# Weights ahead of the adjacency, and the row sums of batch 0 by ScalarE, in a fused two-layer graph kernel

**Profiler page.** The page is one execution under the profiler, slowest core; times in us unless marked ns, Lnnn a source line. Parts: engine busy times, 40 slices in busy tenths (PEclk is TensorE's granted clock), DMA queues, the critical chain, the costliest instruction groups (busy, mean ns, idle before and its releaser), DMA issues.

```text
span 746.9 us, 12411 instructions
## 1 busy us (share of the span) xinstructions
PE 708.1 (95%) x4216; PEld 621.5 (83%) x4216; DVE 462.7 (62%) x1122; ACT 473.9 (63%) x858; POOL 462.6 (62%) x423
## 2 busy tenths in 40 slices
PE   2995999999999999999999999999999999999996
PEld 2885798888978889798988889888888989888796
DVE  5777566666766656675666657667566664635432
ACT  4545776676665777667676766766766676655442
POOL 4765666576675666757666675756667665653342
PEclk9999999999999999999999999999999999999999
DMA  9964566344652465425663246534554245110111
GB/s 247 221 151 95 120 142 169 85 100 116 153 141 58 114 177 135 123 46 142 142 169 86 69 119 159 136 85 112 146 143 115 60 99 147 57 29 1 29 29 28
DMA packets 99518, 83.92 MB, mean 112 GB/s; under 512 B 8576, under 2 KB 91776, under 8 KB 99456
## 3 DMA queue, kind: packets, MB, share of 16 engines
q1 hardware_dynamic: 96768, 81.56, 44.9%
q10 hardware_dynamic: 2688, 1.57, 0.8%
HBM read 74.71 MB, written 8.39 MB: 111 GB/s over the span
## 4 chain that ended last, share of the span: by engine, by line
PE 73%; DVE 10%; ACT 6%; issue 5%; POOL 1%; DVEq 0%; ACTq 0%; POOLq 0%
PE att L772 7%; PE att L774 7%; PE att L773 7%; PE bank_s L774 6%; PE bank_s L772 6%; PE bank_s L773 6%; PE bank_t L772 6%; PE agg L772 6%; PE agg L773 6%; PE agg L774 6%; PE bank_t L774 5%; PE bank_t L773 5%; ACT nat L437 2%; DVE a_t L582 2%; DVE pf L751 2%
## 5 line engine op out<-in xcount | busy, mean ns | idle before, releaser
L405 POOL TENSOR_TENSOR lo<-pf,hi 128x512 fp32r<-128x512 f32 x128 | 165.7, 1295 | 203.9 <-ACT hi L541 203.9
L342 POOL TENSOR_TENSOR lo<-a_t,hi 128x512 fp32r<-128x512 f32 x128 | 166.0, 1298 | 20.3 <-ACT hi L443 18.6
L772 PE MATMUL att<-v_hi,hi 128*128 128x258 f32 x512 | 144.9, 283 | 3.2 <-DVE xs L656 3.2
L751 DVE TENSOR_TENSOR pf<-bank_s,a_t 128x512 f32<-128x512 f32 x118 | 81.3, 689 | 107.6 <-ACT bank_s L532 107.5
L774 PE MATMUL att<-v_hi,lo 128*128 128x258 f32 x512 | 144.4, 282 | 0.0
L773 PE MATMUL att<-v_lo,hi 128*128 128x256 f32 x512 | 144.0, 281 | 0.0
L532 ACT ACTIVATE bank_s<-bank_s,gk 128x512 f32<-128x512 f32 x118 | 77.9, 660 | 94.5 <-PE bank_s L774 93.5
L541 ACT ACTIVATE hi<-pf 128x512 fp32r<-128x512 f32 x128 | 80.7, 630 | 71.0 <-DVE pf L751 69.7
L772 PEld LDWEIGHTS att<-v_hi,hi 128*128 128x128 f32 x512 | 96.3, 188 | 10.2 <-DVE xs L656 6.2
L772 PE MATMUL agg<-hi,h_hi 128*128 128x512 f32 x256 | 103.0, 402 | 0.0
L443 ACT ACTIVATE hi<-a_t 128x512 fp32r<-128x512 f32 x128 | 80.8, 632 | 34.8 <-PE agg L774 13.9
(11 more groups left out here) (150 smaller groups left out, 1419.2 us busy)
## 6 DMA issues: line engine op xcount, KB each, us to landing
rows<-in_adj_dram SPq DMA_DIRECT2D x124, 256.0 KB, 4.6
nat<-in_adj_dram SPq DMA_DIRECT2D x240, 128.0 KB, 2.7
out_dram<-xs SPq DMA_DIRECT2D x64, 128.0 KB, 2.2
xs<-in_x_dram SPq DMA_DIRECT2D x60, 128.0 KB, 4.1
rows<-in_adj_dram ACTq DMA_DIRECT2D x4, 256.0 KB, 8.8
xs<-in_x_dram ACTq DMA_DIRECT2D x4, 128.0 KB, 4.9
xs<-in_L_gnn_W_dram SPq DMA_DIRECT2D x1, 256.0 KB, 6.5
xs<-in_L_gnn_Wq_w_dram SPq DMA_DIRECT2D x1, 256.0 KB, 6.1
```

Source lines behind the costliest of these rows:

```text
L342: pool.tensor_tensor(lo[:, adj_buf(n)], a_t[:, n % RING], hi[:, adj_buf(n)], ALU.subtract).then_inc(a_lo_ready, 1)
L405: pool.tensor_tensor(lo[:, w], pf[:, t % 2], hi[:, w], ALU.subtract).then_inc(p_lo_ready, 1)
L751: dve.tensor_tensor(pf[:, t % 2], score_bank(b, t), a_t[:, (TILES * b + t) % RING], ALU.mult).then_inc(p_ready, 1)
L772: pe.matmul(dst, l_hi, r_hi, start=start, stop=False)
```

**Starting point.**

| what | before |
|---|---|
| time, median of 3 runs | 750.15 us (748.91 to 750.89) |
| profiled execution's own time | 748.71 us |
| its span | 746.9 us |
| busy: PE, DVE, ACT, POOL | 708.1 us (95%), 462.7 (62%), 473.9 (63%), 462.6 (62%) |
| first product on PE starts | 13.55 us |
| last product on PE starts | 741.02 us |
| PE's share of the chain that ended last | 73% |
| mean granted TensorE clock | 0.993 |
| HBM read, written | 74.71 MB, 8.39 MB |

**Computes.**

```python
h = relu(layernorm(x))
x = x + (adj @ (h @ W + b)) / adj.sum(-1, keepdims=True)          # layer 0
h = relu(layernorm(x))
q, k, v = h @ Wq.T + bq, h @ Wk.T + bk, h @ Wv.T + bv              # layer 1
p = adj * exp(q @ k.T)
x = x + (p / p.sum(-1, keepdims=True)) @ v
```

**Change tried.** It does five things.

- The four weights (256 KB each) and two small biases are loaded right behind the first half of batch 0's `x` and ahead of the adjacency, on both queues; `weight_products` is the first work of PE and `split_w` comes ahead of the first transposes on DVE.
- `sum_rows` and `turn_sums` are gone. Batch 0's row blocks 0 to 3 are loaded as natural rows too (four more loads of 512 KB; blocks 0 and 1 into free `a_t` buffers) and summed by ACT.
- The prologue's hand-written order is changed on ACT, DVE and PE: the tile-15 aggregate goes ahead of `v`, `g_split(0, 1)` ahead of `v`, and the second half's `h` and `z` of every batch stand later in the tile loop (`SIDE`).
- In the tile loop the output of a half is written ahead of the side work, and PE waits for it row block by row block and not for all four.
- The last output is computed and stored in parts, on two queues.

```diff
-        (0, 1): ("h", 0, 2), (0, 3): ("h", 0, 3), (1, 2): ("z", 0, 2), (2, 1): ("z", 0, 3),
+        (0, 2): ("h", 0, 2), (1, 1): ("h", 0, 3), (1, 3): ("z", 0, 2), (2, 2): ("z", 0, 3),
...
@@ side_bank @@
-            return {"y": (bank_t[:, :], bank_s[:, :], bank_t[:, :], att[:, 0]),
+            return {"y": (bank_s[:, :], bank_t[:, :], att[:, 0], att[:, 1]),
...
@@ SyncE @@
+                if a == 0 and k < 2:
+                    for g in (0, 2, 1, 3):
+                        sp.dma_start(a_t[R * g:R * g + R, 16 + 2 * k:18 + 2 * k],
+                                     nat_v[a, 0, k, g].rearrange("r (j m) -> r j m", j=2)
+                                     ).then_inc(nat_first[k], 16)
+                    return
...
+            for dst, src in ((wk_f, wk), (wq_f, wq)):
+                sp.dma_start(dst, src.rearrange("(t p) d -> p t d", p=P)).then_inc(weights_in, 16)
...
-            for dst, src in ((w_f, w0), (wq_f, wq), (wk_f, wk), (wv_f, wv)):
-                sp.dma_start(dst, src.rearrange("(t p) d -> p t d", p=P)).then_inc(weights_in, 16)
             load_rows(2)
+            load_nat(0, 0)
+            load_nat(0, 1)
             load_rows(3)
-            load_nat(0, 4)
-            load_nat(0, 5)
+            load_nat(0, 2)
+            load_nat(0, 3)
             load_x(1, 0)
             load_rows(4)
             load_x(1, 1)
+            load_nat(0, 4)
+            load_nat(0, 5)
...
@@ ScalarE @@
             adj_hi(8)
             adj_hi(9)
+            row_sums(0, 0)
+            row_sums(0, 1)
             g_split(0, 0)
-            act.wait_ge(sums_done, 1)
-            act.activation(sums[:, :], bank_s[:, :], ACT.Copy).then_inc(sums_ready, 1)
+            row_sums(0, 2)
+            row_sums(0, 3)
             adj_hi(10)
             adj_hi(11)
...
@@ VectorE @@
             stats_x(0, 0, 4)
+            split_w()
+            h0_split(0, 0)
+            h0_split(0, 1)
+            h0_split(0, 2)
             transpose_tile(0)
             transpose_tile(1)
...
-                    side_lo(side_at(b, t - 1, 3))
                     if t == 1 and b > 0:
                         output(b - 1, 1)
                     if t == (10 if b == B - 1 else 9):
                         output(b, 0)
+                    side_lo(side_at(b, t - 1, 3))
...
-            output(B - 1, 1)
+            output_last()
...
@@ TensorE @@
-                if n < KT:
-                    mm = sum_rows(n)
...
-                if kt == 0:
-                    pe.wait_ge(out_ready, nth(NC, b, t // KT - 1))
...
                 for r in range(QT):
                     q = slice(P * r, P * r + P)
+                    if kt == 0 and b + t > 0:
+
+                        pe.wait_ge(out_ready, (NC * b + t // KT - 1) * QT + r + 1)
...
+            weight_products()
             for n in range(8):
                 aggregate(n)
-            weight_products()
-            turn_sums()
             side(("y", 0, 0))
             side(("y", 0, 1))
...
             aggregate(14)
+            aggregate(15)
             side(("v", 0, 0))
             side(("v", 0, 1))
-            aggregate(15)
```

More of the change, by code:

```diff
@@ L110, in build @@
         ones = sb("ones", [P, P])
-        ones_r = sb("ones_r", [P, P], F32R)
-        sums = sb("sums", [P, Q])
         mhalf = sb("mhalf", [P, QT])
@@ L141, in build @@
         biases_in = sem("biases_in")
+        broadcasts_in = sem("broadcasts_in")
         stored = sem("stored")
@@ L145, in build @@
         ident_ready = sem("ident_ready")
[L146 to L149, removed]
+        nat_first = [sem(f"nat_first{k}") for k in range(2)]
         bprod_ready = sem("bprod_ready")
@@ L162, in build @@
         pv_done = sem("pv_done")
+        last_row = sem("last_row")
         a_hi_ready = sem("a_hi_ready")
@@ L226, in side_bank @@
         def side_bank(kind, n, x):
-            if n > 0 or x >= (QT if kind == "v" else 2) and (kind, x) != ("y", 3) and kind != "y":
+            if n > 0 or x >= (2 if kind in ("h", "z") else QT):
                 return bank_t[:, :]
-            return {"y": (bank_t[:, :], bank_s[:, :], bank_t[:, :], att[:, 0]),
-                    "h": (bank_t[:, :], bank_s[:, :]),
+            return {"y": (bank_s[:, :], bank_t[:, :], att[:, 0], att[:, 1]),
+                    "h": (bank_s[:, :], bank_t[:, :]),
                     "z": (att[:, 0], att[:, 1]),
-                    "v": (att[:, 2], att[:, 3], bank_t[:, :], bank_s[:, :])}[kind][x]
+                    "v": (att[:, 2], att[:, 3], bank_s[:, :], bank_t[:, :])}[kind][x]
         block = ctx.enter_context(nc.Block())
@@ L246, in load_nat @@
             def load_nat(a, k):
-                unit = KT * a + k - QT
+                if a == 0 and k < 2:
[4 more added lines that the diff above has]
+                    return
+                unit = KT * a + k - 2
                 if unit > 1:
-                    sp.wait_ge(rsum_ready, unit - 1)
+                    sp.wait_ge(rsum_ready, unit + 1)
                 for g in (0, 2, 1, 3):
@@ L266, in store @@
                 s = x_tile(a, QT * c)
-                sp.wait_ge(out_ready, nth(NC, a, c))
+                sp.wait_ge(out_ready, nth(NC, a, c, QT))
                 for g in (0, 2, 1, 3):
@@ L273, in _ @@
                 sp.dma_start(xs[R * g:R * g + R, 0:QT], x_v[0, 0, g]).then_inc(x_got[0], 16)
+            for dst, src in ((wk_f, wk), (wq_f, wq)):
+                sp.dma_start(dst, src.rearrange("(t p) d -> p t d", p=P)).then_inc(weights_in, 16)
+            with nc.allow_non_contiguous_dma(reason="two vectors of 256 down the partitions"):
+                sp.dma_start(bqk[:, 0], bq.rearrange("(t p) -> p t", p=P)).then_inc(biases_in, 16)
+                sp.dma_start(bqk[:, 1], bk.rearrange("(t p) -> p t", p=P)).then_inc(biases_in, 16)
             for g in range(2):
@@ L280, in _ @@
             sp.dma_start(b0_all[:, :], b0.rearrange("(a d) -> a d", a=1)
-                         .to_broadcast([P, C])).then_inc(biases_in, 16)
+                         .to_broadcast([P, C])).then_inc(broadcasts_in, 16)
             sp.dma_start(bv_all[:, :], bv.rearrange("(a d) -> a d", a=1)
[L283 to L286, removed]
-            for dst, src in ((w_f, w0), (wq_f, wq), (wk_f, wk), (wv_f, wv)):
-                sp.dma_start(dst, src.rearrange("(t p) d -> p t d", p=P)).then_inc(weights_in, 16)
+                         .to_broadcast([P, C])).then_inc(broadcasts_in, 16)
             load_rows(2)
+            load_nat(0, 0)
+            load_nat(0, 1)
             load_rows(3)
-            load_nat(0, 4)
-            load_nat(0, 5)
+            load_nat(0, 2)
+            load_nat(0, 3)
             load_x(1, 0)
@@ L319, in _ @@
                             load_nat(a, k)
-            store(B - 1, 1)
-            sp.wait_ge(stored, nth(NC, B - 1, NC - 1, LOAD))
+            s = x_tile(B - 1, QT)
+            for part in range(2):
+                sp.wait_ge(out_ready, nth(NC, B - 1, 0, QT) + 2 * part + 2)
+                for g in range(2):
+                    sp.dma_start(out_v[B - 1, 1, g][:, 2 * part:2 * part + 2],
+                                 xs[R * g:R * g + R, s + 2 * part:s + 2 * part + 2]).then_inc(stored, 16)
+            sp.wait_ge(stored, nth(NC, B - 1, 0, LOAD) + 2 * LOAD)
         @block.gpsimd
@@ L346, in add_b0 @@
                 s = x_tile(a, 2 * pair)
-                pool.wait_ge(biases_in, 4 * 16)
+                pool.wait_ge(broadcasts_in, 2 * 16)
                 pool.wait_ge(h0_ready, nth(KT, a, 2 * pair + 1))
@@ L393, in _ @@
             rstd_x1(0, 2)
+            rstd_x1(0, 3)
             adj_lo(18)
             add_b0(1, 1)
-            rstd_x1(0, 3)
             adj_lo(19)
@@ L433, in row_sums @@
             def row_sums(a, k):
-                unit = KT * a + k - QT
+                if a == 0 and k < 2:
+                    act.wait_ge(nat_first[k], LOAD)
+                    first = a_t[:, 16 + 2 * k:18 + 2 * k].rearrange("p j m -> p (j m)")
+                    act.activation(first, first, ACT.Copy,
+                                   accum_out=rsum[:, k:k + 1]).then_inc(rsum_ready, 1)
+                    return
+                unit = KT * a + k - 2
                 act.wait_ge(nat_in[unit % 2], (unit // 2 + 1) * LOAD)
@@ L477, in _ @@
                 act.dma_start(xs[R * g:R * g + R, 0:QT], x_v[0, 0, g]).then_inc(x_got[0], 16)
+            for dst, src in ((wv_f, wv), (w_f, w0)):
+                act.dma_start(dst, src.rearrange("(t p) d -> p t d", p=P)).then_inc(weights_in, 16)
             for g in range(2, G):
@@ L483, in _ @@
                 act.dma_start(rows[R * g:R * g + R, 1], adj_v[0, 0, 1, g]).then_inc(rows_in[1], 16)
-            for n in range(KT):
+            for n in range(3):
+                h0_relu(0, n)
+            adj_hi(0)
+            h0_relu(0, 3)
+            for n in range(1, 4):
+                adj_hi(n)
+            for n in range(4, KT):
                 h0_relu(0, n)
@@ L499, in _ @@
             h1_relu(0, 1)
```

(106 more changed lines are left out.)

2 lines of the change are left out of this document (removed).

**Outcome.** The edit hardly moved the run time (+0.42%).

The kernel with the change takes 753.64 us (median of 7 runs, 752.65 to 754.51), the kernel before 750.89 us beside it (median of 7, 748.62 to 752.08): a ratio of 1.0042, with a 95% interval of 1.0025 to 1.0058. It is slower by 0.4%, where 740 us was forecast.

The account below looks back on a forecast made before the run. The prediction took PE to bound the kernel from 80 us on; prologue, 60 to 80 us, tile loop and tail were to give 3 + 4 + 2.5 + 0.5 = 10 us, so 740 us, range 733.5 to 746 us.

Parts of the forecast that it names:

- The prologue: Start of the kernel up to the transposes of `h`: these were expected about 3 us earlier than before.
- The start on PE: Prologue: weights, `split_w` and three `h0_split` go ahead, making the first aggregate 4 us later on a start of 13.55 us.
- The 10 us that PE was to win: Prologue: 3.7 us of products with ones, plus 6.28 us between the last of these tiles and the first `y`.
- the row sums and their 2 MB: Prologue: four sums join ACT, their 2 MB a DMA close to full; not all of the remaining 6 us arrives.
- Between 60 and 80 us: PE idles 8.1 us there, 4.3 us in one wait for `h`; the new order was to win half, 4 us.
- The tile loop: PE waits 3.2 us for outputs; waiting for the first row block alone, output ahead of side work, saves 2.5 us.
- The tail: The 5.9 us behind the start of the last product: overlapping output and store gives 0.5 us.
- The other side: Prologue held by loads and ACT: start 7 us later, end of layer 0 held 8 us more, about 755 us; slower: 0.03.

**Why the prediction failed.**

**The main cause.** The change lets ScalarE sum four more row blocks, and for that it loads 2 MB more of natural rows into a prologue where it has also set back the adjacency by some 5 us with the weights. These loads made the kernel slower: with only them left out (the same sums taken over rows already on the chip), and the weights still ahead, it took 749.21 us, a ratio of 0.9989 (0.9975 to 1.0003) to the kernel before, where the whole change has 1.0042 (1.0025 to 1.0058). The difference of the ratios, 0.0053, is 4.0 us of 750; by the medians, each against the kernel before beside it, it is 3.5 us (2.75 later against 0.71 earlier).

**How the loads reach the end.** The weights stand ahead of the first adjacency rows, so the first transpose of a tile starts at 15.61 us instead of 10.65, and the buffers for the next rows come free late: SyncE issues those at 21.34 us instead of 15.96, and the DMA has stood empty for about 3 us. From 22.5 to 52 us it is then full, at about 235 GB/s from 30 to 50 us, where the kernel before had a share of 0.59 from 40 to 50. Natural rows land late, and the kernel's order puts other work behind the row sums on ScalarE, which waits with them. The reciprocal of the sums comes at 43.69 us (35.88 before), the transposes of `h` at 52.94 (47.38), the second half's first product with W at 68.54 (62.95). From there on all kernels run alike: in the ten traces, of before, after and the eight kernels with one thing changed, the span ends 683.95 to 684.45 us behind that product. The weights were spread over two issuing queues. The Trainium skill says in "DMA: Bandwidth & Descriptors", section "Issuing engines are not separate DMA queues", that transfers from ScalarE and SyncE run on the same 16 engines and interleave. No run here puts the weights on one queue alone, so none shows what the second queue was worth.

**The prologue: forecast as `h` (layer 1's input, transposed by PE) 3 us earlier; it came 5.6 us later.** This step failed. Three sizes in it:
- The start on PE was forecast 4 us later and came 4.9 us later (18.48 against 13.55). That was near.
- The 10 us that PE was to win were 5.7: the first eight tiles took 13.6 us instead of 16.4 (2.7 of the 3.7 us), and the 6.28 us ahead of the first product with W became 3.4, of which 3.18 are idle. The weight products had filled a time in which PE must wait for the split of `g`, the aggregate, anyway; moved away, they left a hole. About 1.2 us of it come from the new order on ScalarE: two row sums stand ahead of that split, which starts at 33.46 us while the last of the eight tiles ended at 32.3.
- So the first product with W came 0.7 us earlier instead of 6. Against that the prediction set 3 us for the row sums and their 2 MB. From there to `h` the trace after took 5.56 + 0.74 = 6.3 us more than the one before (17.48 against 11.18), more than twice that; with the added loads left out it took 11.50. The warning was in the forecast ("a DMA that is close to full there"), and it was priced as a small tax and not as a queue in which every later load moves.

**One wait taken away is not a gain.** With the sums of blocks 2 and 3 taken from rows already loaded, but the loads kept, ScalarE's idle 5.75 and 1.01 us went, `h` came 6.7 us earlier, and the time stayed at 754.14 us: ScalarE stood 6.78 us for the next load instead. Putting the natural rows ahead of the second pair of adjacency chunks gave 752.66 us, for now the adjacency was late. Less to load, or an earlier start of the loads, moved the end further: with the weights late again and the added loads kept, 750.90 us (ratio 1.0007, 0.9994 to 1.0021), which is 2.6 us less by the ratios. Taking away either the loads or the early weights thus gave back most of the loss or all of it; the rest of the change with neither was not run.

**Between 60 and 80 us: forecast 4 us, got nothing.** The step counted on half of PE's idle time there, by a new order of ScalarE and VectorE. From the transposes of `h` to the second half's first product with W it took 15.57 us before and 15.60 after. PE's wait ahead of that product did fall from 3.31 to 1.76 us, but its work took 1.6 us longer: from 54.0 to 56.5 us the granted clock was 0.50, where before it was 1.00 from 48.0 to 56.0. In the two kernels where ScalarE waits for no natural rows here the stretch took 14.66 and 14.70 us, so the new order was worth some 0.9 us there. Behind that product the wait of 4.3 us for `h` did go, but one of 4.7 us for a tile's low part (`lo`, by GpSimd) came. In all PE waited 9.6 us in the 40 us from 45 us on before, and 9.8 us in the 40 from 50 us on after. The two late `h` of the second half stand on ScalarE at 75.13 and 77.35 us, and the split of the next tile (`hi<-a_t` at 78.35) stands behind them. The step failed because it took a wait's length for its worth and left out what the engine waits for next.

**The tile loop: forecast 2.5 us, got a loss of 1.4.** From the second half's product with W to the last product it took 677.91 us before and 679.27 after. The 3.2 us of waits for outputs went as forecast, but PE now waits 7.3 us for `ht_lo`, the low part of the transposed `h`, which VectorE makes as side work. The later places of the second half's `h` and `z` in the loop (the table `SIDE`) aren't the whole reason: with the old places 4.9 us remained and the time was 754.23 us. That leaves the output ahead of the side work on VectorE, which makes `ht_lo` later; this was only argued, not run alone.

**The tail: forecast 0.5 us, got 1.15.** From the start of the last product to the end it took 6.04 us before and 4.89 after. The forecast's 5.9 us for before count from 741.02 us, the last piece of PE in the chain that ended last; in the timeline the last product starts at 740.86.

By the two traces the four stretches (to `h`, to the second half's product with W, the loop, the tail) give 5.56 + 0.03 + 1.36 - 1.15 = 5.8 us of span; the medians say 2.75. The other side was named, with loads, ScalarE and a late start as its way and 755 us as its price, and it was given 3 chances in 100. In the traces the start came 4.9 us later (7 in that path) and the end of layer 0 waited for the row sums: their reciprocal came 7.8 us later (8 in that path). That chance was the second fault: a path on which three known costs meet in a full DMA deserved a sum of its own.

**What the change is worth without its loads.** With no natural rows of batch 0 loaded it took 747.71 us (0.9964, 0.9948 to 0.9980), and with only the added ones left out and blocks 4 and 5 loaded as early as before 747.12 us (0.9964, 0.9946 to 0.9981): 2.7 to 2.9 us, and not 10. Even there `h` came no more than 0.2 us earlier than before in their traces (47.19 us in the first, 48.63 in the second, 47.38 before): the first tile's product started at 19.77 and 20.33 us instead of 13.55, which takes back what PE wins. These kernels take the sums over other rows than the reference, so they price the loads and nothing more. With the sums by TensorE again and no added loads it took 752.48 us and `h` came at 49.76; with the sums by ScalarE and no added loads, 749.21 us and 46.77. So taking the sums off PE looks worth about 3 us where it costs no load; the two intervals (0.9992 to 1.0034 and 0.9975 to 1.0003) overlap.

What stays open is how much of the loss the later place of blocks 4 and 5 made, apart from the 2 MB (without the 2 MB 749.21 us with the later place and 747.12 with the earlier one, with intervals that overlap), and what the output's new place costs.

**What to carry to other kernels.**

Where the DMA is near full and an engine works in order, price an added load as a delay of every load behind it, and follow the queue to the next waiting instruction, not only to the first. Moving work into an idle stretch gains only if its old place doesn't turn into idle time; look at what else the engine waits for there. To see what a change could give, leave out the suspected load and not the wait: with two row sums taken from rows already there, the wait was gone and the time 754.14 us; with the added loads left out it was 749.21.

**What the runs showed of the hardware.**

The PE clock fell in the prologue after idle time. In the kernel after, PE stood 2.69 us until 45.51 us. The products behind that start 0.24 us apart at first and 0.35 and 0.42 apart soon after. The granted clock was 1.00 from 45.5 to 46.5 us (the higher level, 2.4 GHz) and 0.50 from 46.9 to 49.9 us (the lower, 1.2 GHz):

```profile
46.30 0.40 PE L813 MATMUL agg<-hi,h_hi 128*128 128x512 f32 x1
46.54 0.55 PE L814 MATMUL agg<-lo,h_hi 128*128 128x512 f32 x1
46.89 0.63 PE L815 MATMUL agg<-hi,h_lo 128*128 128x512 f32 x1
47.31 0.63 PE L813 MATMUL agg<-hi,h_hi 128*128 128x512 f32 x1
```

The Trainium skill's "TensorE: Matmul & The Clock Gate", Part 1, says that TensorE runs at 1.2 GHz when idle and 2.4 GHz when busy. The trace agrees on the two levels and on a fall that follows idle time; the fall itself came about 1 us after work had begun again.

The weight products as the first work of PE were slow too: their first group took 2.05 us, where before, in the midst of work, a group of four such products took 1.02. The profile shows a granted clock of 1.00 there (11.7 to 14.0 us), so the rows don't put this down to the clock, and the cause stays open. That group also waited, as all of PE, for two biases of 1 KB, which were 6.9 and 8.4 us on the way among the larger loads:

```profile
11.77 2.05 PE L824 MATMUL att<-xs 128*128 128x256 f32 x4 [11.77 <-DVE bprod L712]
```

Single executions of one kernel lie up to 5 us apart (748.55 to 753.6 us with the row sums by TensorE again), which no run here explains; a profile is one of them.
